# One tower of tokenizer, attention and experts: the second weights in long rows, small transfers on ScalarE's queue, part of w1 loaded early

## The chip, the cores and the metric

The kernel runs on one core of a Trainium2 chip. Its engines are TensorE (PE; the rows give its weight loads as PEld), VectorE (DVE), ScalarE (ACT), GpSimd (POOL) and SyncE (SP). Each has its own instruction stream, and they meet only through semaphores. Sixteen DMA engines move data; here transfers are issued by SyncE and by GpSimd, and after the change by ScalarE too. The metric is the device time of one execution in microseconds, the median of several.

## The reference, cut to what matters

Everything is fp32. 64 images give 1024 tokens of D = 192, 16 tokens an image.

```python
h = tokenizer(x)                              # shifts, patches of 16x16, layernorm, matrix (3840, 192)
h = h + attention(layernorm(h))               # within each image's 16 tokens
x = layernorm(h)                              # hn2 in the kernel
# spectral part: v = clip(x @ v_w + v_b); a = -2 + v - 1j; two recurrences d - 1/c along the 16 places
#   G = 1 / (d + e - a);  feats = (G.real, G.imag), clipped at 10
# experts: E = 8, F = 768, the best K = 2 of a softmax over x @ gate_w + gate_b, weights renormalized
h1 = gelu(einsum('bnd,edf->bnef', x, w1) + b1)      # tanh form
y = einsum('bnef,efd->bned', h1, w2) + b2
out = h + sum over e of comb[e] * y[e] + bk_scale * (feats @ out_w + out_b)
```

## The kernel before

The work goes through stages, and all of it is ordered by hand: each engine has one list of instructions with waits on semaphores.

- **Tokenizer, attention** (to about 80 us). Matmuls in fp32, or split in a high and a low part (fp32r). SyncE loads pixels and weights in 17 transfers and then the small parameters, without waits.
- **w1** (8 experts, 192 x 768) is held in two parts: rows 0 to 127 (w1al, w1ah) and rows 128 to 191, twice (w1bl, w1bh). SyncE loads the first part in four pairs of experts when the tokenizer's matmuls are done (t_sum, 36.7 us), the second in eight transfers of 384 KB when attention's values are made (pe_vg, 62.3 us): w1bh and the first pair of w1bl lie in memory that the tokenizer and attention use before. `high_w1(c)` on ScalarE copies an expert's part with the sign turned and rounded, 16 copies in all; after each two GpSimd adds the result to the loaded rows by an accumulating DMA, which leaves the low part.
- **hn2.** When the second layernorm is done, half by half, SyncE writes its 1024 rows to DRAM in two transfers of 384 KB (hn2_rows), from which rows are gathered later. Then it waits for the end of attention (pe_o, p_hb) and loads w2, one expert a transfer (576 KB): w2s overlies attention's tiles. Partition p of an expert's chunk c holds row c * 128 + p, so 768 bytes a run. After two experts SyncE waits for vT and moves it to v2 in two transfers of 2 KB each (the spectral part's v, two copies of 64 images x 16 places, written v<-vT in the rows); then six experts of w2.
- **Spectral part.** GpSimd waits for v2, makes `slope`, and runs `grow_chain`: 16 steps, one after another, three instructions each on GpSimd and two on VectorE, of which GpSimd does the first 9 (ON_POOL), 6 before and 3 behind its part of the routing table. VectorE does steps 9 to 15 and then `features`: products, a reciprocal and so on, to z; SyncE moves z into rows_last in two transfers.
- **Routing.** PE makes gate logits, VectorE the best two experts, each pair's slot, one-hot matrices of block (ohblk) and of offset (ohoff, 16 instructions, L1021) and the list of experts by block (emap). GpSimd multiplies ohblk by tile numbers (L444; it waits for v_blk), ScalarE by row numbers, PE turns it all into a table of tokens by slot in 16 matmuls, and VectorE reads it (L1036), makes gid and later the weights cw and comb. GpSimd gathers the rows of the first blocks, splits cw in three bf16 parts and makes three products (wtab, L502), from which PE makes the weights by slot.
- **Experts.** 20 blocks of 128 rows. For a block PE turns the gathered rows (`turn_x`), ScalarE makes high parts (`high_x`), VectorE low parts (`low_x`), PE multiplies by w1 in two halves of 384 columns (`up`), ScalarE does Gelu, PE turns the result in six 128 x 128 pieces (`turn_h`, into b2k and b3, read by `take_h`), and `down` multiplies by w2. Down of a block is issued behind up of the next. The result is scaled and added to the output by GpSimd's scatter. Before the loop PE makes `base`: four pairs of products of rows_last (comb, feats, ones) with last_w; VectorE adds them to hb, and SyncE writes hb to the output, on which the first scatter waits (d_base). The first two pairs stand ahead of the second block's up, the other two behind it, and PE waits for w2 (s_w2) ahead of the first block.

PE has `idle_work` between the stages, matmuls whose result nobody reads.

## Time and profile before

| what | value |
|---|---|
| median of 3 runs | 239.6 us (239.34 to 241.62) |
| the profiled execution, its own time | 240.22 us |
| its span | 238.4 us |
| PE, PE weight load, VectorE | 83%, 72%, 57% of the span |
| ScalarE, GpSimd | 40%, 37% |
| mean granted clock of PE | 0.922 |
| moved by DMA | 29.5 MB, mean 124 GB/s |

The span is from the first to the last record of the profile; 1.8 us of the execution's own time lie around it. Times in rows are microseconds from the span's start. A busy share is an average over stages; which engine sets the end of a stage is read from the chain of waits and from the timeline.

### The profile page before, as it was taken

To read this page: it belongs to the slowest core of one execution; us is meant where nothing else is said; L and a number is where in the kernel's file an instruction comes from. 1 tells how busy PE (TensorE), PEld (TensorE's weight loads), DVE (VectorE), ACT (ScalarE), POOL (GpSimd) and SP (SyncE) were. 2 spreads that over 40 slices of the span, in tenths; PEclk is the share of its full clock that TensorE was granted. 3 is DMA by queue.
4 is the path that set the end of the run, shared out by engine and by line. 5 is a ranking of instruction groups with operands and counts; after the bars stand their busy time and mean duration, and the time that the engine had idled before them with its cause. 6 is when DMAs were issued, how large, how long until landed. Compare 5 with 4: busy or idle time off the path is not lost.

```text
span 238.4 us, 4112 instructions
## 1 busy us (share of the span) xinstructions
PE 196.8 (83%) x1173; PEld 171.6 (72%) x1174; DVE 136.0 (57%) x440; ACT 94.7 (40%) x217; POOL 88.3 (37%) x117
## 2 busy tenths in 40 slices
PE   8999999769998779300874999999999999999830
PEld 8999984349877475100443999999999999999830
DVE  5899997994588835920692444454445444544500
ACT  2351442689986674100061224334333433343300
POOL 6000061155012014008673036465456545654250
PEclk9999999999999995955598599999999999999995
DMA  6999406936399999999211123322221232224100
GB/s 208 308 367 411 112 0 222 365 78 132 73 220 222 240 213 184 153 236 371 86 34 37 66 82 40 52 33 34 34 33 35 35 46 33 48 35 47 17 5 5
DMA packets 19491, 29.50 MB, mean 124 GB/s; under 512 B 3017, under 2 KB 14279, under 8 KB 19480
## 3 DMA queue, kind: packets, MB, share of 16 engines
q1 hardware_dynamic: 14632, 20.95, 28.7%
q0 software_dynamic: 4848, 8.41, 22.3%
q8 instruction: 6, 0.10, 0.2%
q14 instruction: 5, 0.04, 0.1%
HBM read 21.42 MB, written 3.54 MB: 105 GB/s over the span
## 4 chain that ended last, share of the span: by engine, by line
PE 47%; DVE 25%; DMA 10%; SPq 5%; issue 4%; POOL 3%; ACT 2%; DVEq 0%; POOLq 0%
PE psE L1426 16%; PE psT L1419 5%; DMA v<-vT 5%; PE psT L1406 4%; DVE early L764 3%; DMA attn<-in_mult_w_dram 3%; PE psT L1408 3%; PE psT L1413 3%; PE psT L1412 3%; PE psT L1407 3%; DVE early L778 3%; SPq L322 2%; DVE early L770 2%; DVE bn L842 2%; PE bank L1447 2%
## 5 line engine op out<-in xcount | busy, mean ns | idle before, releaser
L1426 PE MATMUL psE<-attn,qk 128*128 x240 | 43.4, 331 | 1.0 <-DVE qk L1101 1.0
L1426 PEld LDWEIGHTS psE<-attn,qk 128*128 128x128 f32 x240 | 38.5, 190 | 2.4 <-issue 1.5
L717 ACT ACTIVATE qk<-psT 128x384 f32<-128x384 f32 x40 | 19.2, 480 | 50.8 <-PE psT L1419 50.8
L1101 DVE COPY qk<-psT 128x384 f32<-128x384 f32 x40 | 20.5, 553 | 15.4 <-PE psT L1419 15.4
L1193 PE MATMUL psT<-early,X 128*128 128x193 f32 (+1 forms) x128 | 22.2, 327 | 0.0
L1193 PEld LDWEIGHTS psT<-early,X 128*128 128x128 f32 (+1 forms) x128 | 21.1, 190 | 0.0
L1406 PE MATMUL psT<-w1ah,xan 128*128 x40 | 18.0, 449 | 1.3 <-ACT xbh L714 1.2
L459 POOL DMA_INDIRECT xg<-hn_rows,cur x11 | 10.9, 991 | 18.3 <-DVE cur L1119 18.3
L1419 PE MATMUL psT<-cst,qk 128*128 128x128 f32 x120 | 17.0, 279 | 0.0
L1094 DVE SCALAR_TENSOR_TENSOR xal<-bank,xan 128x128 fp32r<-128x128 f32 x21 | 6.1, 292 | 17.6 <-ACT xbb L710 17.6
L534 ACT ACTIVATE early<-X 128x1024 f32<-128x1024 f32 (+1 forms) x8 | 8.5, 1057 | 18.9 <-DVE early L778 10.0
L1419 PEld LDWEIGHTS psT<-cst,qk 128*128 128x128 f32 x120 | 14.9, 144 | 0.7
L459 POOL DMA_INDIRECT xg<-hn_rows,gid x10 | 10.0, 1000 | 14.4 <-PE bank L1400 10.0
L1374 PE MATMUL psT<-shared 128*128 128x52 bf16 x16 | 0.9, 220 | 16.6 <-POOL shared L444 16.6
L479 POOL DMA_INDIRECT out_dram<-bw_sb,cur x7 | 11.1, 1586 | 8.3 <-DVE bw_sb L1114 3.3
L1408 PE MATMUL psT<-w1bl,xbh 66*128 x40 | 14.0, 349 | 0.0
L1413 PE MATMUL psT<-w1bh,xbb 128*128 x40 | 13.9, 347 | 0.0
L1412 PE MATMUL psT<-w1ah,xal 128*128 x40 | 13.8, 346 | 0.0
L1407 PE MATMUL psT<-w1al,xah 128*128 x40 | 13.8, 345 | 0.0
L479 POOL DMA_INDIRECT out_dram<-g_sb,cur x7 | 11.1, 1589 | 6.2 <-issue 3.2
L1374 PEld LDWEIGHTS psT<-shared 128*128 128x128 bf16 x16 | 0.7, 119 | 17.1 <-issue 17.1
L1173 PE MATMUL psT<-offb 128*128 128x512 bf16 x38 | 12.6, 484 | 0.0
(342 smaller groups left out, 447.2 us busy)
## 6 DMA issues: line engine op xcount, KB each, us to landing
attn<-in_w_dram SPq DMA_DIRECT2D x8, 576.0 KB, 8.8
X<-in_pixels_dram SPq DMA_DIRECT2D x6, 512.0 KB, 11.1
w1al<-in_w_dram SPq DMA_DIRECT2D x4, 768.0 KB, 8.1
w1al<-w1ah POOLq DMA_DIRECT2D x4, 768.0 KB, 10.4
w1bl<-in_w_dram SPq DMA_DIRECT2D x8, 384.0 KB, 8.3
attn<-in_mult_w_dram SPq DMA_DIRECT2D x6, 480.0 KB, 10.2
w1bl<-w1bh POOLq DMA_DIRECT2D x4, 384.0 KB, 12.3
X<-in_pixels_dram SPq DMA_DIRECT2D x2, 384.0 KB, 8.0
```

What stands on the lines that cost most here:

```text
L459: pool.indirect_dma_start(rows[:, :], None, hn2_rows, bass.IndirectOffsetOnAxis(index, 0)).then_inc(landed, 16)
L479: pool.indirect_dma_start(out, bass.IndirectOffsetOnAxis(index, 0), rows[:, :], None, bounds_check=last_row, oob_is_err=False, compute_op= ...
L717: act.activation(hg[:, part * FH:(part + 1) * FH], (b0, b1)[part][:, 0:FH], ACT.Gelu_apprx_tanh).then_inc(S["a_ge"], 1)
L1101: dve.tensor_copy(hT[:, 3 * part:3 * part + 3, :].rearrange("p c n -> p (c n)"), (b2k, b3)[part][:, 0:FH]).then_inc(S["v_hgT"], 1)
L1193: pe.matmul(tview[:, t // 2, t % 2, 0:D + 1], X[0:k, c, tok(t)], weff[0:k, c, :], start=(i == 0 and t % 2 == 0), stop=(i == CHUNKS - 1), s ...
L1406: pe.matmul(dst, xan[:, :], w1ah[:, bass.ds(e, 1), fs], start=True, stop=False)
L1407: pe.matmul(dst, xah[:, :], w1al.bitcast(F32R)[:, bass.ds(e, 1), fs], start=False, stop=False)
L1408: pe.matmul(dst, xbh[0:HI + 2, :], w1bl.bitcast(F32R)[0:HI + 2, bass.ds(e, 1), fs], start=False, stop=False)
L1412: pe.matmul(dst, xal[:, :], w1ah[:, bass.ds(e, 1), fs], start=False, stop=False)
L1413: pe.matmul(dst, xbb[:, :], w1bh[:, bass.ds(e, 1), fs], start=False, stop=True).then_inc(S[f"pe_up{part}"], 1)
L1419: mm = pe.transpose((b2k, b3)[part][:, (c % 3) * P:(c % 3 + 1) * P], hg[:, c * P:(c + 1) * P], ident)
L1426: mm = pe.matmul(b4[:, 0:D], hT[:, c, :], w2s[:, bass.ds(e * FC + c, 1), :], start=(c == 0), stop=(c == FC - 1))
```

## The change

- w2 is read with six neighbouring rows to a partition: partition p holds rows 6p to 6p + 5 of an expert, 4608 bytes in a run. So that the columns match, Gelu reads its half of 384 columns in the order (n c) and writes column 6n + c to piece c, place n.
- hn2's two transfers and v2's two are issued by ScalarE, in its own instruction stream, behind waits there. SyncE issues all of w2 as soon as attention is done.
- Three of the four pairs of w1's second part are loaded behind the small parameters, without a wait; the pair 0 stays where it was. ScalarE's copies and GpSimd's accumulating transfers go in the order of pairs 1, 2, 3, 0.
- GpSimd does 4 steps of the chain instead of 9, all before its part of the table, and no longer waits for VectorE's one-hots. VectorE does 4 to 11, then the first low part of x, 12 to 15, and features, with the second low part in between.
- PE's waits for comb, z and the four pairs of base products come behind the second block's up; VectorE adds all four within block 0. The wait for w2 stands ahead of the first down. Gate logits of three tiles, not two, stand ahead of the second half's turn.

```diff
-ON_POOL = 9
+ON_POOL = 4
...
             sp.dma_start(b1r[:, :], bias1).then_inc(S["d_b1"], 16)
+            def thin_weights(g):
+                for i in range(2):
+                    sp.dma_start(w1bl[i * HI:(i + 1) * HI, 2 * g:2 * g + 2, :],
+                                 w1[2 * g:2 * g + 2, LO:D, :].rearrange("e p f -> p e f")).then_inc(d_wb[g], 16)
+            for g in range(1, PAIRS):
+                thin_weights(g)
             sp.wait_ge(S["t_sum"], 1)
...
             sp.wait_ge(S["pe_vg"], 2)
-            for g in range(PAIRS):
-                for i in range(2):
-                    sp.dma_start(w1bl[i * HI:(i + 1) * HI, 2 * g:2 * g + 2, :],
-                                 w1[2 * g:2 * g + 2, LO:D, :].rearrange("e p f -> p e f")).then_inc(d_wb[g], 16)
-            for f in range(2):
-                sp.wait_ge(S["v_hnb"], f + 3)
-                sp.wait_ge(S["a_hn"], (f + 3) * (HALF - SPLIT))
-                sp.dma_start(hn2_rows[f * HT:(f + 1) * HT].rearrange("(t p) d -> p t d", p=P),
-                             hn[:, half[f], :]).then_inc(S["d_hn2"], 16)
+            thin_weights(0)
             sp.wait_ge(S["pe_o"], 2)
             sp.wait_ge(S["p_hb"], 2)
-            def second_weights(e):
-                sp.dma_start(w2s[:, e * FC:(e + 1) * FC, :],
-                             w2[e].rearrange("(c p) d -> p c d", p=P)).then_inc(S["s_w2"], 16)
-            for e in range(2):
-                second_weights(e)
-            sp.wait_ge(S["a_vT"], 1)
-            for d in range(2):
-                sp.dma_start(v2[d * IMAGES:(d + 1) * IMAGES, :],
-                             vT[:, :].rearrange("t (b n) -> t b n", n=PLACES)).then_inc(S["d_v"], 16)
-            for e in range(2, E):
-                second_weights(e)
+            for e in range(E):
+                sp.dma_start(w2s[:, e * FC:(e + 1) * FC, :],
+                             w2[e].rearrange("(p c) d -> p c d", c=FC)).then_inc(S["s_w2"], 16)
...
-            for g in range(PAIRS):
-                low_of_pair(w1bl[0:HI, 2 * g:2 * g + 2, :], w1bh[0:HI, 2 * g:2 * g + 2, :], E + 2 * g + 2)
+            for i, g in enumerate((1, 2, 3, 0)):
+                low_of_pair(w1bl[0:HI, 2 * g:2 * g + 2, :], w1bh[0:HI, 2 * g:2 * g + 2, :], E + 2 * i + 2)
...
-            grow_chain(0, 6)
+            grow_chain(0, ON_POOL)
...
-            pool.wait_ge(S["v_tabr"], TOP * TILES)
-            grow_chain(6, ON_POOL)
...
             take_weights(0)
-            high_w1(8)
-            high_w1(9)
+            high_w1(10)
+            high_w1(11)
...
             take_weights(1)
+            high_w1(12)
             for f in range(2):
                 deviation(f, f + 4)
                 act.wait_ge(S["v_nmr"], f + 3)
                 norm_rows(hb, f)
+                act.wait_ge(S["v_hnb"], f + 3)
+                act.wait_ge(S["a_hn"], (f + 3) * (HALF - SPLIT))
+                act.dma_start(hn2_rows[f * HT:(f + 1) * HT].rearrange("(t p) d -> p t d", p=P),
+                              hn[:, half[f], :]).then_inc(S["d_hn2"], 16)
                 if f == 0:
-                    high_w1(10)
-                    high_w1(11)
+                    high_w1(13)
...
-            for c in range(12, 2 * E):
+            for c in (14, 15, E, E + 1):
                 high_w1(c)
             act.wait_ge(S["pe_vT"], 1)
             act.activation(vT[:, :], b4[0:TILES, 0:P], ACT.Copy).then_inc(S["a_vT"], 1)
+            act.wait_ge(S["a_vT"], 1)
+            for d in range(2):
+                act.dma_start(v2[d * IMAGES:(d + 1) * IMAGES, :],
+                              vT[:, :].rearrange("t (b n) -> t b n", n=PLACES)).then_inc(S["d_v"], 16)
...
             def gelu(part):
-                act.activation(hg[:, part * FH:(part + 1) * FH], (b0, b1)[part][:, 0:FH],
+                rows = slice(part * FH // FC, (part + 1) * FH // FC)
+                act.activation(hg.rearrange("p (c n) -> p c n", c=FC)[:, :, rows],
+                               (b0, b1)[part][:, 0:FH].rearrange("p (n c) -> p c n", c=FC),
                                ACT.Gelu_apprx_tanh).then_inc(S["a_ge"], 1)
...
-            grow_chain(ON_POOL, PLACES)
-            features(lambda: low_x(0))
-            low_x(1)
-            for q in range(2):
-                add_base(q)
+            grow_chain(ON_POOL, 12)
+            low_x(0)
+            grow_chain(12, PLACES)
+            features(lambda: low_x(1))
...
                 if b == 0:
-                    for q in range(2, TILES // 2):
+                    for q in range(TILES // 2):
                         add_base(q)
...
-            gate_logits(range(2))
+            gate_logits(range(3))
             turn_rows(1, 4, b1, "pe_h2T")
-            gate_logits(range(2, HALF)).then_inc(S["pe_gate"], 1)
+            gate_logits(range(3, HALF)).then_inc(S["pe_gate"], 1)
...
             pe.wait_ge(S["d_bias"], 32)
-            pe.wait_ge(S["s_w2"], 16 * E)
             pe.wait_ge(S["v_emap"], 1)
...
-            pe.wait_ge(S["a_combT"], 2)
-            pe.wait_ge(S["v_sw"], 1)
-            pe.wait_ge(S["d_feat"], 32)
-            base(0)
-            base(1)
             e_down = pe.snap(last_expert, min_val=0, max_val=E - 1)
...
             turn_x(xg[0])
-            for q in range(2, TILES // 2):
-                pe.wait_ge(S["v_out"], q - 1)
+            pe.wait_ge(S["a_combT"], 2)
+            pe.wait_ge(S["v_sw"], 1)
+            pe.wait_ge(S["d_feat"], 32)
+            for q in range(TILES // 2):
+                if q >= 2:
+                    pe.wait_ge(S["v_out"], q - 1)
                 base(q)
             pe.wait_ge(S["v_hgT"], 2)
             pe.wait_ge(S["v_wslot"], 1)
+            pe.wait_ge(S["s_w2"], 16 * E)
             down(e_down)
```

## Rows read from the trace of the kernel before

**Rows 1.** The page's busy tenths in 40 slices, clock, DMA.

```profile
PE   8999999769998779300874999999999999999830
...
PEclk9999999999999995955598599999999999999995
DMA  6999406936399999999211123322221232224100
GB/s 208 308 367 411 112 0 222 365 78 132 73 220 222 240 213 184 153 236 371 86 34 37 66 82 40 52 33 34 34 33 35 35 46 33 48 35 47 17 5 5
```

**Rows 2.** Chain of waits in order of time: start, duration, what.

```profile
94.98 11.44 DMA v<-vT
...
112.87 0.90 POOL shared L444
...
126.08 2.47 DMA qk<-z
128.68 2.30 PE bank L1447 x8
...
136.19 1.49 PE bank L1447 x8
137.69 2.15 PE psE L1426 x12
```

**Rows 3.** Issues of v and hn2: ns shortest/median/longest, first and last start.

```profile
L330 SPq DMA_DIRECT2D v<-vT x2: 2667/2844/3022, 91.9 to 95.0; - x2
...
L316 SPq DMA_DIRECT2D hn_rows<-hn x2: 365/370/374, 81.2 to 85.6; - x2
```

**Rows 4.** DMA view of 85 to 115 us: queues; an issue, KB, us to landing.

```profile
q1 hardware_dynamic: 7449, 5.50, 61.8%
q0 software_dynamic: 375, 1.55, 42.0%
...
hn_rows<-hn SPq DMA_DIRECT2D x1, 384.0 KB, 9.9
```

**Rows 5.** Timeline of 79 to 126 us: start, duration, engine, line, operation.

```profile
79.45 0.20 ACT L554 ACTIVATE sd<-var 128x4 f32<-128x4 f32 x1 [1.41 <-DVE var L847]
...
91.20 0.27 ACT L690 ACTIVATE vT<-psE 8x128 f32<-8x128 f32 x1 [1.32 <-PE psE L1360]
...
98.76 2.69 DVE L1021 TENSOR_SCALAR shared<-offb,slotf 128x128 bf16<-128x128 bf16 x16 [0.16 <-DVE shared L1016]
...
102.52 0.16 DVE L1033 CAST emap<-emtf 1x26 int32<-1x26 f32 x1
...
107.29 0.23 POOL L429 TENSOR_TENSOR qk<-qk 128x19 f32<-128x19 f32 x1
...
114.75 0.21 DVE L1036 COPY tab<-psT 128x52 f32<-128x52 f32 x1 [12.07 <-PE psT L1374]
...
120.99 0.33 PE L1399 MATMUL bank<-cst,xg 128*128 128x128 f32 x1 [0.61 <-DMA xg<-hn_rows,gid]
...
121.95 2.81 POOL L502 TENSOR_TENSOR shared<-shared,cwb 128x416 bf16<-128x416 f32 x3
...
122.91 0.91 DVE L1085 TENSOR_SCALAR qk<-qk 64x3 f32<-64x3 f32 x1
...
124.27 0.34 PE L1413 MATMUL psT<-w1bh,xbb 128*128 x1
...
125.23 0.17 DVE L1089 TENSOR_SCALAR z<-z 64x32 f32<-64x32 f32 x1
```

**Rows 6.** VectorE's chain steps by source line: ns shortest/median/longest, first and last start.

```profile
L1069 DVE SCALAR_TENSOR_TENSOR qk<-qk,slope x7: 223/228/295, 118.0 to 120.9; 128x10 f32<-128x10 f32 x1, 128x9 f32<-128x9 f32 x1, 128x8 f32<-128x8 f32 x1, 128x7 f32<-128x7 f32 x1
```

**Rows 7.** Timeline of one block in the loop.

```profile
148.01 0.47 ACT L717 ACTIVATE qk<-psT 128x384 f32<-128x384 f32 x1
...
149.81 0.82 PE L1419 MATMUL psT<-cst,qk 128*128 128x128 f32 x6
```

**Rows 8.** Timeline of attention: VectorE's reduce with a step.

```profile
73.14 1.04 DVE L925 TENSOR_REDUCE ct<-attn 128x64 f32<-128x512 f32 x1
```

## The prediction

> **What bounds the kernel now.** Read the page's slices first [rows 1]: each is 5.96 us, counted from 0. From slice 23 on (137 us) PE is at 9, at full clock: a loop over 20 blocks of 128 rows that is bound by PE. Slices 17 and 18 (101 to 113 us) are the opposite: PE is at 0, its clock granted at 0.5, while the DMA engines are full. The chain of waits says why [rows 2]: a transfer of 4 KB, v<-vT, is waited for from 94.98 us to 106.42; then GpSimd works alone up to 113.77; then PE makes the table of tokens (read by VectorE at 114.75 [rows 5]), and after VectorE's weights, features and z (landed 128.55) and PE's base products, the first matmul of the second layer, down, starts at 137.7. From there to the end (238.4 - 137.7 = 100.7 us) every block looks like the one before; I take that piece as unchanged. So the question is how early the first down starts.
>
> The tile v shows the cause of the wait [rows 3]: vT is ready at 91.47 [rows 5], but SyncE spends 2.8 us on each of its two issues, which a free queue does in 0.37 (the hn2 rows), since the transfers of hn2 and two of w2 are still ahead in the same queue.
>
> **Step 1, v lands.** On ScalarE's queue only hn2 stands ahead of it. Bounds: z, two like transfers on a quiet machine, lands 3.15 us after VectorE's last operation (125.40 to 128.55 [rows 2, 5]), so 91.5 + 3.1 = 94.6 is the earliest; the latest is where it lands now, 106.4. In between: the second hn2 transfer took 9.9 us from its issue at 85.6 [rows 3, 4], to 95.5, with other queues busy, and v stands behind it again. I take 96. That w2 now runs beside it in another queue, begun at about 80 instead of 86 (SyncE no longer waits for hn2), need not hold it up: between 85 and 115 us the two queues moved 7449 packets of some 740 bytes and 375 of some 4130 [rows 4], a ratio nearer to equal bytes than to equal packets, so small packets aren't counted one against one large.
>
> The Trainium skill speaks against this step. In "DMA: Bandwidth & Descriptors", section "Issuing engines are not separate DMA queues", it says that DMAs of all issuing engines run on the same 16 DMA engines and interleave, so that another queue saves only the time of issuing. What that would give is the first rival below.
>
> **Step 2, the table.** From v's landing GpSimd makes slope (to 107.29, 0.9 with the start), then steps of the chain, six in 107.29 to 112.87, so 0.93 us each, then its half of the table operand, 0.90 [rows 2, 5]. With four steps: 96 + 0.9 + 3.7 + 0.9 = 101.5. VectorE's 16 one-hot operations end at 101.45, its block list at 102.68 [rows 5]; it reads PE's table only after that. So with no interference the reading moves from 114.75 to 102.7. But GpSimd's chain now lies beside VectorE's one-hots, which it never did. What they cost each other: while GpSimd ran its three products at 121.95 (0.94 each), a 64x3 TENSOR_SCALAR of VectorE took 0.91 us [rows 5], as long as GpSimd's instruction. Lower bound nothing, 102.7; upper bound: all one-hots wait until GpSimd is done, 101.5 + 2.7 + 1.2 = 105.4. I take 104.5, nearer to the upper end, as that row is a wait for a whole instruction. **Gain 114.75 - 104.5 = 10.2 us.**
>
> **Step 3, from the table to the first down.** Before, counted from the reading of the table at 114.75: VectorE's chain from +3.2, first turn of gathered rows +6.2, both halves of the first up end at +9.7, base products from +13.9 (PE waits for z), first down +22.9 [rows 2, 5, 6]. After, on the same count:
> - The turn stays at +6.2. VectorE runs 8 steps before the low part of x, (120.9 - 118.0)/6 = 0.48 each [rows 6], 0.5 for the wider ones: 3.2 + 4.0 = 7.2, in time, as that part ran at 122.2 (+7.4) before. But GpSimd's three products (2.8 us, at about +5.5) now fall on the chain instead of on the features. There they made an operation of 0.2 us into 0.91, and the next as long: 1.4 us. Bounds 0 and 2.8; I take 1, so up ends at +10.7.
> - Then without waiting for z: turn, weight table, second up, six transposes, turn. About 3.8 us at full clock, and 0.4 for ScalarE's high parts: +14.9.
> - z: the low part done at +8.8, four steps 1.9, features with the second low part 2.9 (121.1 to 125.4 before [rows 5, 6], less the 1.4 that they waited for GpSimd), landing 3.1: +16.7. PE waits 1.8 us, where it waited 3.1.
> - Four pairs of base products, 1.49 for two at full clock [rows 2]: 3.0, then down at +19.7. **Gain 22.9 - 19.7 = 3.2 us**, half of it because no work is left in the slice at half clock (131 to 137 [rows 1]).
>
> **Parts at nothing.** *w1's second part early*: six transfers of 384 KB, 2.36 MB, some 6.5 us at the 367 GB/s of a slice of loads, go behind the small loads; the DMA digits are 4 and 0 from 24 to 36 us [rows 1], so they are through before w1's first part, which starts in slice 6. If they were not, each microsecond over would delay ScalarE's first high parts of w1 by as much. *w2 in long rows*: its last bytes are asked for at the first down, at about 124; they were in by 115 and start earlier. The rewrite of its rows has no bearing on the time while that cover stands. *Order on ScalarE*: one copy of w1 goes into an idle of 1.41 before 79.45 [rows 5]; the two hn2 issues (0.37 each) take the place of copies that go. If the v issues stall ScalarE 2.8 us each as they did SyncE, its exponentials move to about 99, and their reader comes at 105 or later. *Three gate tiles before the turn*: 0.4 us moved into a wait as long. *Gelu in w2's order*: it reads PSUM in steps of six words; the row of before is 0.47 contiguous [rows 7]. The nearest row with a step, VectorE's reduce with a step of 16 words over 512 elements in 1.04 us [rows 8], is some 1.5 times what I see for contiguous operands. In the loop the second Gelu ends at 148.48 and PE asks at 149.81 [rows 7]: 1.33 us for the growth of both, so each may go to 1.13. Bounds 0.47 and 0.8: nothing either way.
>
> **Sum.** 10.2 + 3.2 = 13.4 us off the profiled execution, 240.2 to 226.8. That execution lies 0.6 above the median of the runs, 239.6. Forecast 226.2.
>
> **The rivals.**
> *v lands late.* If hn2 and v share the engines packet by packet with w2's long rows and GpSimd's accumulating transfers, they are through only when those are. From 80 us the work left is 4.7 MB of w2, 0.8 of hn2, 1.2 accumulated: 6.7 MB at the 213 to 371 GB/s of the slices since 66 us that are full of transfers [rows 1], ends between 98 and 111; take 103. Then the table is read at 103 + 0.9 + 3.7 + 0.9, and PE's table 0.9 (113.77 to the reading at 114.75), 109.4, five late: 231. For it: the long queue of rows 3. Against: the byte ratio of rows 4. By the Trainium skill's section named above this is the case. Chance 0.2.
> *No mutual waiting.* VectorE and GpSimd do not hold each other up, the table is read at 102.7 and the 1 us in step 3 falls away: 223.5. For it: the chain's short steps leave gaps. Against: the 0.91. Chance 0.16.
> *The clock falls again.* After PE's idle time before 128.68 the granted clock was 0.5 (1.2 GHz) for slice 22 [rows 1]. If the 1.8 us do the same, four bases cost 4.6 instead of 3.0 (2.30 for two [rows 2]) and the down and up behind them some 2 more: 230. Chance 0.1.
> *Slower: Gelu becomes the bound of the loop.* If the step of six words costs more than 1.13 us per Gelu, every block grows by twice the excess, 19 times: it eats the 13.4 us at 1.13 + 13.4/38 = 1.48 us, 3.1 times the row of before; at 2.0 us the time is 226 + 33 = 259. For it: no row shows ScalarE reading PSUM in such steps. Against: 1.5 times in rows 8. Chance 0.04. The Trainium skill's page "SBUF — State Buffer", section "Door 1: The DMA port swizzle", says that PSUM is served in lines of two fp32 words and that non-contiguous access slows matmuls much; it gives no figure for ScalarE, and no row here tests it.
>
> **How the numbers follow.** The forecast itself, 224.5 to 229, has 0.5. From 222.5 (no waiting, 223.5, and a microsecond to spare) to 232 (late v, 231, and one more) lie eight in ten. A kernel like this can be told from no change at about 1%, 2.4 us. All cases but the last are faster by more: 0.95, with 0.01 kept back for what I don't see; within 1% 0.02 (Gelu at some 1.4 us); slower 0.03.
>
> **What would show it.** v's landing at 95 to 97; the one-hots stretched beyond 2.7 us; the table read at 104 to 105; z landing before PE is at its base products or 2 us after; the first down at 124; 100.7 us from there to the end. Wrong if v lands after 100, if Gelu takes over 1.1 us, or if another transfer (the last accumulated parts of w1, the bias rows) becomes what PE waits for before the first up at 111.

## The result, and the profile after

| | median | runs | range |
|---|---|---|---|
| kernel before | 240.57 us | 20 | 239.33 to 242.83 |
| changed kernel | 240.49 us | 20 | 235.64 to 243.08 |

The medians agree within 0.1 us, and the spans of the two traces within 0.4 (238.0 against 238.4). The ratio, which leaves out every execution more than 1.5% above its kernel's fastest (13 of the changed kernel's 20, its profiled one of 239.86 us among them, and none of the kernel before), is 0.989, 95% interval 0.984 to 0.993. So the change gained 1.1% by the ratio and nothing by the medians, where 5.6% was forecast. The table of the experiments gives both, with the number of runs in each ratio; a trace is read here for where its stages lie.

The slices of the page after, against [rows 1]:

```profile
PE   8999999878999779900759899999999999999830
...
PEclk9999996799999995685597979999999999999995
DMA  6999999865056999991001222222221232323100
GB/s 201 311 375 409 209 224 258 336 144 117 19 132 132 177 215 340 264 272 69 18 18 37 83 73 36 49 33 36 32 33 35 38 43 33 49 35 45 17 5 5
```

The hole of PE is still at slices 17 and 18, and the DMA engines are full up to it. In slices 4 and 5 (24 to 36 us) they are now busy, at 209 and 224 GB/s. The chain of waits shows both stages:

```profile
36.35 7.90 DMA w1al<-in_w_dram
...
96.26 12.63 DMA v<-vT
...
113.49 0.90 POOL shared L435
...
130.11 2.23 DMA qk<-z
132.48 1.53 PE bank L1443 x8
134.01 1.56 PE bank L1443 x8
135.58 3.16 PE psE L1422 x12
```

v lands at 96.26 + 12.63 = 108.89, later than before (106.42 [rows 2]). The timeline of the same trace:

```profile
44.28 1.58 ACT L554 ACTIVATE w1ah<-w1al 128x768 fp32r<-128x768 f32 x2 [5.83 <-DMA w1al<-in_w_dram]
45.98 0.18 DVE L850 RECIPROCAL rstd<-sd 128x4 f32<-128x4 f32 x1 [3.08 <-ACT sd L542]
...
94.69 0.27 ACT L682 ACTIVATE vT<-psE 8x128 f32<-8x128 f32 x1 [2.31 <-PE psE L1357]
94.99 2.20 ACTq L685 DMA_DIRECT2D v<-vT  x2
102.23 2.69 DVE L1019 TENSOR_SCALAR shared<-offb,slotf 128x128 bf16<-128x128 bf16 x16
109.07 0.27 POOL L430 TENSOR_SCALAR slope<-v 64x16 f32<-64x16 f32 x1 [13.46 <-DMA v<-vT]
115.37 0.21 DVE L1034 COPY tab<-psT 128x52 f32<-128x52 f32 x1 [9.21 <-PE psT L1371]
120.35 2.82 POOL L490 TENSOR_TENSOR shared<-shared,cwb 128x416 bf16<-128x416 f32 x3
120.43 0.83 DVE L1066 TENSOR_TENSOR qk<-qk 128x11 f32<-128x11 f32 x1
121.29 0.92 DVE L1067 SCALAR_TENSOR_TENSOR qk<-qk,slope 128x11 f32<-128x11 f32 x1
122.46 0.74 DVE L1067 SCALAR_TENSOR_TENSOR qk<-qk,slope 128x10 f32<-128x10 f32 x1
132.48 3.10 PE L1443 MATMUL bank<-last_w,qk 11*128 11x192 f32 x16 [0.95 <-DMA qk<-z]
```

Three things answer to [rows 5]. vT is copied 3.5 us later (91.20 before), because ScalarE's first copy of w1, called the split below since it splits off the high part, waits for its transfer until 44.28 (41.08 in the trace before). The square root sd, which VectorE's reciprocal needs, stands behind it in ScalarE's list: 3.08 us of idle in the attention. The table is read at 115.37 (114.75 before). From there to the first down it is 135.58 - 115.37 = 20.2 us (22.9 before).

Why w1's first part comes later, by windows (columns behind the five engines' busy times: granted clock, DMA share, GB/s):

```profile
28.00:32.00 4.00, 3.70 (x23) 3.40 (x22) 3.93 (x10) 3.04 (x6) 0.00 (x0) 1.00 1.04 215
...
34.00:36.00 2.00, 2.00 (x19) 2.00 (x18) 0.52 (x2) 0.00 (x0) 1.84 (x3) 1.00 1.04 224
36.00:38.00 2.00, 1.76 (x11) 0.97 (x12) 1.20 (x7) 0.52 (x3) 0.99 (x3) 0.89 0.97 177
...
42.00:44.00 2.00, 2.00 (x6) 0.48 (x5) 0.83 (x7) 0.00 (x0) 0.00 (x0) 0.50 1.00 382
```

The early transfers, which write 64 partitions each, fill the engines at 215 to 224 GB/s and are not through at 36.35, when the first part is issued; that part, 128 partitions, moves at 382. The granted clock of 0.50 (1.2 GHz), which this trace has from 38 to 44 us, is not the cause: in e3, e5 and e16 it is 1.00 there, and the split starts at 44.5 all the same. The same 64-partition transfers had that rate in the kernel before (slices 11 and 12 of [rows 1], 220 and 222), where the forecast should have looked for it:

```profile
65.00:70.00 5.00, 5.00 (x31) 3.93 (x30) 3.77 (x9) 4.41 (x9) 0.35 (x1) 1.00 1.06 229
```

And on ScalarE's queue the rows of hn2 took longer than on SyncE's: 11.1 and 18.7 us for the two transfers, where the second took 9.9 before [rows 4]. The second, issued at 88.1, landed at 106.8, and v, behind it in the same queue, 2 us later. By the issues of the DMA view (median us to landing, 9.0 before):

```profile
hn_rows<-hn ACTq DMA_DIRECT2D x2, 384.0 KB, 14.9
```

### The profile page after: what moved, and what is told of

Its sections match the earlier page's. It is cut to its first block, busy times and chain, and to the rows that moved or that the text cites. A ratio compares the mean times of both kernels' runs of the same rounds, so it can differ in the third digit from the quotient of the medians.

```text
span 238.0 us, 4107 instructions
## 1 busy us (share of the span) xinstructions
PE 201.0 (84%) x1173; PEld 174.2 (73%) x1174; DVE 137.8 (58%) x450; ACT 94.8 (40%) x217; POOL 83.9 (35%) x102
## 4 chain that ended last, share of the span: by engine, by line
PE 48%; DVE 24%; DMA 14%; issue 4%; POOL 3%; ACT 2%; SPq 1%; ACTq 1%; DVEq 0%; POOLq 0%
PE psE L1422 16%; DMA v<-vT 5%; PE psT L1415 5%; PE psT L1402 3%; DMA w1al<-in_w_dram 3%; DVE early L762 3%; DMA attn<-in_mult_w_dram 3%; PE psT L1404 3%; PE psT L1408 3%; PE psT L1403 3%; PE psT L1409 3%; DVE early L776 3%; DVE early L768 2%; DVE qk L1067 2%; DVE bn L840 1%
## 5 line engine op out<-in xcount | busy, mean ns | idle before, releaser
L1422 PE MATMUL psE<-attn,qk 128*128 x240 | 44.4, 336 | 1.0 <-DVE qk L1099 1.0
L1422 PEld LDWEIGHTS psE<-attn,qk 128*128 128x128 f32 x240 | 39.3, 193 | 2.4 <-issue 1.5
L447 POOL DMA_INDIRECT xg<-hn_rows,cur x11 | 10.9, 988 | 18.3 <-DVE cur L1117 18.3
L1415 PE MATMUL psT<-cst,qk 128*128 128x128 f32 x120 | 16.4, 273 | 0.0
L467 POOL DMA_INDIRECT out_dram<-bw_sb,cur x7 | 11.1, 1585 | 8.3 <-DVE bw_sb L1112 3.3
L467 POOL DMA_INDIRECT out_dram<-g_sb,cur x7 | 11.1, 1588 | 6.2 <-issue 3.2
L375 POOL DMA_DIRECT2D w1al<-w1ah x4 | 3.7, 917 | 23.6 <-ACT w1ah L554 23.3
## 6 DMA issues: line engine op xcount, KB each, us to landing
attn<-in_mult_w_dram SPq DMA_DIRECT2D x6, 480.0 KB, 10.3
```

What stands on the lines that cost most here:

```text
L447: pool.indirect_dma_start(rows[:, :], None, hn2_rows, bass.IndirectOffsetOnAxis(index, 0)).then_inc(landed, 16)
L467: pool.indirect_dma_start(out, bass.IndirectOffsetOnAxis(index, 0), rows[:, :], None, bounds_check=last_row, oob_is_err=False, compute_op= ...
L1415: mm = pe.transpose((b2k, b3)[part][:, (c % 3) * P:(c % 3 + 1) * P], hg[:, c * P:(c + 1) * P], ident)
L1422: mm = pe.matmul(b4[:, 0:D], hT[:, c, :], w2s[:, bass.ds(e * FC + c, 1), :], start=(c == 0), stop=(c == FC - 1))
```

## The experiments

All traces in one table. "Split" is the start of ScalarE's first copy of w1; "wait" is the piece of the chain from about the start of v's second issue to its landing; "down" is the first one, by the chain of waits (the timeline has it up to 0.1 us sooner). Medians are over all runs; a ratio is to runs of the kernel before that were taken beside the experiment.

| run | split | vT | wait | v lands | table read | down | median us | ratio to before | runs in ratio |
|---|---|---|---|---|---|---|---|---|---|
| before | 41.08 | 91.20 | 11.44 | 106.42 | 114.75 | 137.69 | 240.57 | |  |
| changed | 44.28 | 94.69 | 12.63 | 108.89 | 115.37 | 135.58 | 240.49 | 0.989 [0.984, 0.993] | 7 of 20 |
| e1 | 41.23 | 91.38 | 18.58 | 111.53 | 118.01 | 139.82 | 244.75 | 1.022 [1.014, 1.029] | 4 of 4 |
| e2 | 42.80 | 93.46 | 7.28 | 102.31 | 108.90 | 133.13 | 237.93 | 0.984 [0.979, 0.989] | 7 of 10 |
| e3 | 44.55 | 95.46 | 10.72 | 107.75 | 114.23 | 134.82 | 238.12 | 0.988 [0.980, 0.997] | 4 of 4 |
| e4 | 40.67 | 91.35 | 11.21 | 105.34 | 113.63 | 136.60 | 239.81 | 0.997 [0.992, 1.001] | 8 of 10 |
| e5 | 44.57 | 94.86 | 13.64 | 110.07 | 106.88 | 135.19 | 237.14 | 0.986 [0.975, 0.996] | 3 of 4 |
| e6 | 42.05 | 92.51 | 13.21 | 107.29 | 104.55 | 126.41 | 233.19 | 0.973 [0.966, 0.980] | 3 of 4 |
| e7 | 45.60 | 96.90 | | early | 108.95 | 130.78 | 229.93 | 0.953 [0.946, 0.961] | 4 of 5 |
| e8 | 43.46 | 93.50 | 1.9 | 96.9 | 105.36 | 126.82 | 228.88 | 0.950 [0.940, 0.960] | 3 of 4 |
| e9 | 43.80 | 93.84 | 8.72 | 104.12 | 110.60 | 132.14 | 237.67 | 0.987 [0.980, 0.993] | 3 of 4 |
| e10 | 42.49 | 92.34 | | not waited for | 104.18 | 128.93 | 236.26 | 0.972 [0.964, 0.979] | 2 of 4 |
| e11 | 40.87 | 91.91 | | not waited for | 103.94 | 126.75 | 232.76 | 0.967 [0.961, 0.974] | 4 of 4 |
| e12 | 40.48 | 90.96 | | not waited for | 102.93 | 122.81 | 233.50 | 0.971 [0.965, 0.977] | 4 of 4 |
| e13 | 44.54 | 95.25 | 9.84 | 106.16 | 114.44 | 137.37 | 239.36 | 0.992 [0.987, 0.997] | 4 of 4 |
| e14 | 41.07 | 91.00 | 9.44 | 101.52 | 108.02 | 130.17 | 234.12 | none formed | 1 of 4 |
| e15 | 40.84 | 92.15 | | not waited for | 104.18 | 126.60 | 230.58 | 0.956 [0.953, 0.960] | 6 of 6 |
| e16 | 44.47 | 95.15 | 11.37 | 108.08 | 114.57 | 135.99 | 238.10 | 0.990 [0.982, 0.998] | 4 of 6 |
| e17 | 42.87 | 93.85 | 8.55 | 103.47 | 110.14 | 131.77 | 236.16 | 0.982 [0.974, 0.990] | 5 of 6 |

**e1: w1's second part late again.**

```diff
-            for g in range(1, PAIRS):
-                thin_weights(g)
...
-            thin_weights(0)
+            for g in (1, 2, 3, 0):
+                thin_weights(g)
```

> The changed kernel with all four pairs of w1's second part loaded where the kernel before loads them (after pe_vg), in the new order of pairs; the computation is whole. Theory A (the six early transfers, which run at about 225 GB/s where w1's first part runs at 380 to 400, are still moving when w1's first part is issued and push it back): pair 0 of w1's first part is there by about 41 us instead of 44.25, the split at L554 starts at about 41.1 instead of 44.3, vT is copied about 2.5 us earlier than 94.7. Against it, the eight transfers now move between 60 and 75 us, beside nothing that waits for them. What the end does depends on v: if the small transfers on ScalarE's queue still wait among w2's packets, v lands about 12 us after its issue, so at 104 to 107, and the time is 2 to 3 us below that of the changed kernel, about 234 to 237. Theory B (the half rate costs nothing, the later vT is only the clock in the gate logits): L554 still waits until about 44 for its transfer, and the time is that of the changed kernel within 0.5%.

The first half of theory A holds: the split is back at 41.23 and vT 3.3 us earlier. The end was wrong, for A and for B: 2.2% slower than before. v waits 18.58 us,

```profile
92.95 18.58 DMA v<-vT
```

and the rows ahead of it 23.8 us in the median:

```profile
hn_rows<-hn ACTq DMA_DIRECT2D x2, 384.0 KB, 23.8
```

The transfers that no longer run in the tokenizer are issued from 62.6 us on instead, and the engines are then busy throughout from 64 to 110 us; the changed kernel leaves them idle from 70 to 72 and nearly so to 74, and is through at 108. v lands behind all of it. So the early load costs the attention 3 us and is worth more than that: 3.3% in the changed kernel by the ratios (0.989 against 1.022), 1.8% by the medians and by the first down (4.2 us sooner). Without it the rest of the change loses 2.2%.

**e2: w2 issued after v.**

```diff
+            sp.wait_ge(S["d_v"], 32)
             for e in range(E):
                 sp.dma_start(w2s[:, e * FC:(e + 1) * FC, :],
```

> The changed kernel with one wait more on SP: no transfer of w2 is issued before v has landed (d_v at 32); the computation is whole. Theory A (v's two transfers of 64-byte packets share the engines with w2's packets, so that they are held while w2 lasts): the normalized rows land within 5 us of their issue, v lands 2 to 3 us after its last issue of about 97.2, at 98 to 100; the table is read at 106 to 108, since the one-hots of VectorE now fill the time until about 106; w2 moves from 99 to about 113 and is through before the first down at about 126 to 128, so that the time is 229 to 233. Theory B (v is late because its packets are slow by themselves, 2048 packets of 64 bytes, or because ScalarE issues it late): v lands later than 104 all the same, the table is read after 111, w2 ends after 120, and the time is between that of the changed kernel and 2% more.

Between the two. The rows land in 4.7 us and v 6.6 us sooner than in the changed kernel, but not at 98 to 100: with no byte of w2 moving it still waits 7.28, and the time is above A's. (Each of v's two transfers is 4.0 KB in the DMA view, 64 rows of 64 bytes, not 2 KB and not a share of 2048 packets.) The chain, and windows of this trace before and after v's landing:

```profile
95.03 7.28 DMA v<-vT
...
96.00:98.00 2.00, 2.00 (x8) 1.31 (x8) 0.77 (x4) 1.32 (x3) 0.00 (x0) 0.50 1.00 98
...
106.00:108.00 2.00, 0.00 (x0) 0.03 (x1) 0.00 (x0) 0.00 (x0) 1.67 (x5) 0.50 1.01 399
```

From 96 to 98 only GpSimd's accumulating transfers move beside v itself, and the engines are fully busy at 98 GB/s; at 106 w2 fills them as much at 399. Of this factor of four, about two goes with accumulating from SBUF, where w2 comes from DRAM, and about two with the 64 partitions: the accumulating transfers of w1's first part, 128 partitions, fill the engines of the changed kernel at 200 to 214 GB/s from 48 to 52 us,

```profile
48.00:50.00 2.00, 1.68 (x10) 0.86 (x8) 1.97 (x6) 1.73 (x4) 0.00 (x0) 1.00 1.01 214
```

and plain loads to 64 partitions ran at 215 to 229. e2 gains little because w2, held back, now delays the first gathered rows (the gather is issued at 110.05, they are there at 117.1).

**e3 and e4: the length of w2's rows.** e3 is the changed kernel with rows of 768 bytes, e4 the kernel before with rows of 4608, Gelu's order to match.

```diff
-                             w2[e].rearrange("(p c) d -> p c d", c=FC)).then_inc(S["s_w2"], 16)
+                             w2[e].rearrange("(c p) d -> p c d", p=P)).then_inc(S["s_w2"], 16)
```

> The changed kernel with w2 loaded again in rows of 768 bytes, and Gelu writing in the order of before; all else as changed; the computation is whole. Theory A (between two queues the engines change over packet by packet, whatever a packet's size, so that long w2 rows take most of the bytes and the small packets of v wait): with w2 in packets of a sixth of the size the normalized rows and v get about half of the time, v lands at 97 to 101 instead of 108.9, the table is read at about 106 to 109, and the time is 230 to 234. Theory B (what counts is the number of bytes of w2 left, or the way of v itself): v lands at 106 to 110 as in the changed kernel, and the time agrees with it within 1%. Gelu's own mean is 479 or 480 ns in either order.

> The kernel before with w2 read in six neighbouring rows a partition (4608 bytes) and Gelu writing in that order; nothing else is changed; the computation is whole. Theory A (packet by packet): in the kernel before, v and w2 are on one queue but for the first two experts, so v waits for what is ahead of it; with long rows the normalized rows and v come a little sooner or at the same time, v lands between 100 and 107 instead of 106.4, the time is between 233 and 240. Theory B (long rows move no sooner, Gelu's scattered read costs): Gelu's mean rises above 0.50 us, and the time is that of the kernel before or up to 1% more.

Theory B holds in e3: v at 107.75, the time that of the changed kernel by the ratio. In e4 no time moves beyond the interval. v lands 1.1 us sooner both times, with short rows in e3 and with long ones in e4, so what packets w2 is cut into is not what holds v; but the rows ahead of v do land sooner in e3, in 10.3 us instead of 14.9. The long rows, by themselves, neither gain nor cost anything clear. Gelu takes 479 or 480 ns in the mean of 40 in all traces of this study, read in steps of six words or contiguously.

**e5 and e6: GpSimd's product ahead of its wait for v; then the whole chain on VectorE.**

```diff
+            pool.wait_ge(S["v_blk"], 1)
+            pool.tensor_tensor(tabr[:, :, 1, :], ohblk[:, :, :], ...
             pool.wait_ge(S["d_v"], 32)
             grown(pool.tensor_scalar(slope[0:IMAGES, :], v2[0:IMAGES, :], -2.0, None, ALU.add))
...
-ON_POOL = 4
+ON_POOL = 0
```

> The changed kernel with GpSimd's product for the slot table (L435) moved ahead of its wait for v (d_v), so that the table no longer stands behind v; the computation is whole. Theory A (the table is late only because GpSimd's queue makes it wait for v): the product runs right after VectorE has made the block indicators, at 102 to 103, the table is read at 105 to 107 instead of 115.4, the first gathered rows land with the end of w2 at 109 to 111, and the set of the first base moves from 132.5 to 126 to 129, now set by v's own way through the chain to z; the time is 233 to 236 by the interval's middle, 2 to 4 us under the changed kernel. Theory B (what ends last is v's way to z, through 16 steps and two transfers, whenever the table comes): z lands at 131 or later and the time agrees with the changed kernel within 0.5%.

> As the run before, and all sixteen steps of the chain on VectorE (ON_POOL 0), whose step takes 0.45 us against 0.92 us of GpSimd's; the computation is whole. Theory A (v's way to z is on the path once the table is early, and GpSimd's products for the weights no longer fall on VectorE's chain because they can run at 107 to 112): v at 109, sixteen steps in 7.5 us, the features in 3 us, z issued at 120 and landed at 122.5; the second up ends at 118 to 120, base runs at 122.5, the first down at 125 to 127, and the time is 228 to 231. Theory B (the gathered rows or the clock take the place): first down at 129 or later, the time 232 or more.

In e5 the table is early and nothing is gained:

```profile
106.88 0.19 DVE L1034 COPY tab<-psT 128x52 f32<-128x52 f32 x1
...
110.15 0.27 POOL L435 TENSOR_SCALAR slope<-v 64x16 f32<-64x16 f32 x1 [6.75 <-DMA v<-vT]
...
116.59 1.10 POOL L447 DMA_INDIRECT xg<-hn_rows,gid  x1 [2.09 <-issue]
```

The row numbers were ready at 107.7, the gather is issued at 116.59: it stands in GpSimd's list behind the wait for v and behind the four steps. Theory A had forgotten that. In e6 the steps are gone from GpSimd, the gather goes out at 109.69, 2.4 us after v, and the first down moves to 126.41, as A had it; the time, 2.7% off the kernel before, is B's.

**e7 and e8: v early.** e7 loads v2 from eight rows of the constants, issued at 39 and 40 us (not at 55 to 65, as expected); e8 is e2 without the four accumulating transfers of w1's second part. So neither computes the reference's values; they ask for the time alone.

```diff
+            for d in range(2):
+                sp.dma_start(v2[d * IMAGES:(d + 1) * IMAGES, :],
+                             cst[0:TILES, 0:P].rearrange("t (b n) -> t b n", n=PLACES)).then_inc(S["d_v"], 16)
```

```diff
-            for i, g in enumerate((1, 2, 3, 0)):
-                low_of_pair(w1bl[0:HI, 2 * g:2 * g + 2, :], w1bh[0:HI, 2 * g:2 * g + 2, :], E + 2 * i + 2)
+            pool.wait_ge(S["a_hi"], 2 * E)
```

> The changed kernel with v2 loaded between 55 and 65 us from eight rows of the constants instead of from vT, so that the chain, z and with it the base rows have other values; it asks what the changed kernel would do if v came early. Theory A (the prediction's steps after v hold): GpSimd's product waits for the indicators only, the table is read at 104.5 to 106.5, z lands before the second up is done, base follows at full speed without waiting, and the time is 224 to 228, as predicted for an early v. Theory B (w2, still moving until about 109, holds the gathered rows, or the clock falls, so that an early v gives less): first gathered rows later than 110, first down after 128, the time 230 or more.

> As the run in which w2 waits for v, and the four accumulating transfers of GpSimd that take the high part off w1's second part are left out, so that this part enters the products too large. Theory A (the 5 us that v still needed beyond 2.3 us there were spent among the accumulating transfers, which kept the engines at a busy share of 1.0 and 98 GB/s until 101): with them gone v lands 2 to 3 us after its second issue, at 97 to 99, the normalized rows within 3 us. Theory B (v's own 128 packets of 64 bytes, or ScalarE's queue, are slow by themselves): v still takes 5 us or more from its second issue. Time under A: v 3 to 4 us sooner moves the table only to 105 to 106, where the one-hots end, and the gathered rows still share with w2, so 232 to 236.

e8, with v where theory A had it, and a time below A's 232 to 236:

```profile
93.80 1.89 ACTq L685 DMA_DIRECT2D v<-vT  x2
...
97.01 0.28 POOL L430 TENSOR_SCALAR slope<-v 64x16 f32<-64x16 f32 x1 [2.71 <-DMA v<-vT]
...
100.82 3.39 DVE L1019 TENSOR_SCALAR shared<-offb,slotf 128x128 bf16<-128x128 bf16 x16 [0.15 <-DVE shared L1014]
...
105.36 0.19 DVE L1034 COPY tab<-psT 128x52 f32<-128x52 f32 x1
```

v lands 3.2 us after vT's copy is done at 93.77 (SyncE, which waits for it too, issues at 96.93); the normalized rows took 2.5. So, with w2 held back, the accumulating transfers alone made the difference between 1.9 and 7.28 in the column "wait". The changed kernel without them, but with w2 ahead of v, was not run. With v early both kernels run at 0.950 to 0.953, that is 228 us where before is 239.6: near what the changed kernel would do without its late v, though e8 also spares the engines the accumulating work. (e7's trace has the table at 108.95, later than A's 104.5 to 106.5, since its whole attention ran late, with vT at 96.90, and the first down at 130.78, as B had it; its time lies just above A's.)

**e9, e14, e16, e17: which queue.** e9: rows on SyncE (the second half behind four experts), v alone on ScalarE's queue. e14: rows, two experts, v, six experts on SyncE, as before. e16: both rows on SyncE ahead of w2, v alone on ScalarE's. e17 is e14 again.

```diff
+            row_copy(0)
             sp.wait_ge(S["pe_o"], 2)
...
             for e in range(E):
+                if e == 4:
+                    row_copy(1)
```

> The changed kernel with the normalized rows issued on SP again, the first half ahead of w2, the second after four of its experts, so that ScalarE's queue carries nothing but v; the computation is whole. Theory A (one packet of ScalarE's queue moves for each packet of the others, so v waits for the row packets ahead of it in its own queue and for 8 packets a DMA engine of its own): without the rows ahead, v takes 8 turns of 0.4 to 0.7 us, lands 4 to 7 us after its second issue, at 100 to 104, the table is read at 108 to 111 instead of 115.4, and the time is 1.5 to 3% under the changed kernel, 231 to 236. Theory B (what holds v is the work of the accumulating transfers and w2 as such, whatever stands ahead in its own queue): v lands after 106 and the time agrees with the changed kernel within 1%.

> The changed kernel with hn2 and v issued by SyncE in the order of the kernel before (hn2, two experts of w2, v, six experts); all else as changed; the computation is whole. Theory A (ahead of v stand two experts instead of a share with all eight, and the accumulating transfers): v lands at 102 to 106 instead of 108.9, the table is read at 108 to 112, and the time is 1 to 2% under the changed kernel. Theory B (v comes with the end of the accumulating transfers and w2, whichever queue has it): v lands at 107 to 110, and the time agrees with the changed kernel within 1%.

> The changed kernel with both row transfers of hn2 on SP ahead of all of w2, so that w2 starts at about 86 instead of 82, and v alone on ScalarE's queue; the computation is whole. It differs from the run with v alone only in the place of the second row transfer, and from the run with rows and v on SP only in v's queue. Theory A (v's own queue is indifferent; what matters is that the rows are not ahead of v among all of w2): v lands 7 to 9 us after its second issue, as in both, and the time is that of the run with rows and v on SP. Theory B (v gains by standing ahead of six experts in SP's queue): v lands later than there by 1 us or more, and the time is 1% or more above it.

> The run with rows and v on SP once more, five rounds beside the run above, since its single interval could not be formed and its trace had w1's first part 2 to 3 us sooner than other traces with three pairs early. Theory A (the route by itself takes 2 to 3% off the kernel before): ratio 0.965 to 0.98 again, wherever the split at L564 starts in this trace. Theory B (the earlier w1 there was chance, and the gain with it): the split starts at 43 or later, the table is read at 110 or later, and the ratio is 0.98 to 0.99.

v alone in its queue waits 8.72 (e9: it lands at the edge of A, the time is B's) and 11.37 (e16, nearer to B), on SyncE behind two experts 9.44 and 8.55; by the ratios the time of e9 and e16 is that of the changed kernel. e14 looked like 2 to 3% under the changed kernel, but its trace had the split 3 us earlier than most; in e17 the split is at 42.87, the table at 110.14 and the ratio 0.982, near theory B. The intervals of e17 and of the changed kernel overlap: the move to ScalarE's queue cost 0.7% by the ratios (1.8% by the medians), perhaps nothing, and no run shows that it gained. Where the rows stand ahead of v on ScalarE's queue and w2 has long rows (changed, e1, e5, e6), v lands 0.6 to 1.4 us after the engines have gone quiet; in e9, e14, e16 and e17 it lands 4 to 7 us before, and in e3, where short w2 rows let the rows ahead through sooner, 3.6 before. This speaks for the rows ahead. But e14 and e17, the same kernel, differ by 0.9 us in "wait", and e9 and e16, which differ only in the place of the second row transfer, by 2.7: how much is w2 and how much the rows can't be split from these runs.

**e13: the early load alone**, in the kernel before, with the same lines as in the diff of the change.

> The kernel before with three pairs of w1's second part loaded in the tokenizer, and ScalarE's and GpSimd's order of pairs to match; hn2, v, w2, the chain and base stay as before; the computation is whole. Theory A (the early load takes 2.4 MB out of the full stretch from 62 to 113 us; this is the part of the change that gains, since the changed kernel without it was 3.3% slower, and the move of the rows and v to ScalarE's queue is the part that loses): attention 3 us later, but v lands at 103 to 105 instead of 106.4 and w2 is in by 110, and the time is 0.5 to 2% under the kernel before. Theory B (it only pays beside the new queues): the attention's 3 us pass through to the end, v lands at 107 or later, and the time is 0 to 2% over the kernel before.

0.8% faster: within A's range. But v lands at 106.16, not at 103 to 105: the attention's delay eats what the freed engines give.

**e10, e11, e12, e15: a version in which nothing waits for v.** e10: e9, and GpSimd issues product and gathers first; slopes and chain are VectorE's. e11: e10 with two pairs early instead of three. e12: e11 with base behind the first down. e15: e11 with the first low part of x after step 5 of the chain, not 12.

```diff
-            pool.wait_ge(S["d_v"], 32)
-            grown(pool.tensor_scalar(slope[0:IMAGES, :], v2[0:IMAGES, :], -2.0, None, ALU.add))
...
+            dve.wait_ge(S["d_v"], 32)
+            link(dve.tensor_scalar(slope[0:IMAGES, :], v2[0:IMAGES, :], -2.0, None, ALU.add))
...
-            for g in range(1, PAIRS):
+            for g in (1, 2):
                 thin_weights(g)
...
-            grow_chain(ON_POOL, 12)
+            grow_chain(ON_POOL, 5)
             low_x(0)
-            grow_chain(12, PLACES)
+            grow_chain(5, PLACES)
```

> As the run before, and nothing of GpSimd waits for v: its product and the two gathers come first, v's slopes and all sixteen steps are VectorE's, after the expert weights; the computation is whole. Theory A (in the changed kernel v held the table and the gathers only through GpSimd's queue): gathers issued at 105 to 107, first rows landed at 108 to 110, z landed at 119 to 122, first down at 122 to 125, time 225 to 229. Theory B (the gathered rows wait among w2's packets, or the clock at 1.2 GHz holds the first products): first rows after 111, first down after 126, time 230 or more.

> As the run before, with only two pairs of w1's second part loaded in the tokenizer (1.57 MB, about 7 us at 220 GB/s, so through by 34 instead of 37.5) and the other two after pe_vg; the computation is whole. Theory A (three pairs early hold w1's first part back by 3 us): pair 0 of w1's first part has landed by 41.5, the attention and all after it run 2 to 3 us earlier, and the time is 1% lower, 223 to 227. Theory B (the later pairs push the accumulating transfers and w2 back by as much, as when all four were late): the split at L554 starts by 41.5, but w2 and the rows are later, and the time is the same within 0.5% or worse.

> As the run before, with the eight base rows moved behind the first down, so that TensorE does not wait for z ahead of it; the computation is whole. Theory A (1 to 3 us of waiting for z stand ahead of the first down): the first down starts when the second up is done, base follows without a wait, and the time is 1 to 3 us lower, 221 to 225. Theory B (base's place is indifferent, the wait moves behind the first down, or the output rows written later hold the first scatter): within 0.5% of the run before.

> The run with two pairs early, no wait of GpSimd for v and all steps on VectorE, with the low part of the first block's x after the fifth step instead of the twelfth; the computation is whole. Theory A (TensorE stood from 112 to 115.4 for that low part): the first up's last products start 2 to 3 us sooner, the second up ends 2 us sooner, base then waits for z, which comes 0.6 us later, and the time is 0.5 to 1.5 us lower, 230 to 232. Theory B (z sets the start of base anyway): the same within 0.5%.

e10 has the table at 104.18 and the gather at 105.96, as A said, but the first down at 128.93, as B said: TensorE now waits for the low part of x, which VectorE's twelve steps delay, and from 128 to 132, where the down lies, the granted clock is 0.50 (1.2 GHz). e11 brings the split to 40.87; the interval of its ratio overlaps e10's. In e12 the first down is 4 us sooner than in e11 and the time no better:

```profile
122.81 2.21 PE L1426 MATMUL psE<-attn,qk 128*128 x12 [1.34 <-DVE qk L1103]
...
132.14 1.63 POOL L472 DMA_INDIRECT out_dram<-g_sb,sid  x1 [8.94 <-DMA out_dram<-hb]
```

The first scatter waits 8.94 us for the output rows that now come later, the granted clock is 0.50 (1.2 GHz) from 130 to 134, and the second down starts at 134.53, in e11 at 133.19. e15 is the fastest version that computes the whole, 4.4% under the kernel before:

```profile
104.18 0.19 DVE L1035 COPY tab<-psT 128x52 f32<-128x52 f32 x1
...
105.97 1.06 POOL L452 DMA_INDIRECT xg<-hn_rows,gid  x1 [5.26 <-DVE gid L1038]
...
110.70 0.29 DVE L1096 SCALAR_TENSOR_TENSOR xal<-bank,xan 128x128 fp32r<-128x128 f32 x1
...
126.53 3.90 PE L1426 MATMUL psE<-attn,qk 128*128 x12
```

The low part comes at 110.70 instead of 114.77, but the first down lies where it lay in e11. The runs are 1.1% better all the same; where that lies one trace each does not show.

## Why the prediction was wrong, point by point

The forecast was 226.2 us, the range 222.5 to 232.0; the ratio makes it 0.989 x 239.6 = 237.0, the medians no change. In the profiled execution, which the sum put at 226.8, the misses add up: the table is read 10.9 us later than forecast (115.37 against 104.5), from table to first down it took 0.5 more and from there to the end 1.7 more. That makes 239.9, and 239.86 was measured.

- **Step 1 failed: "I take 96".** v landed at 108.9, and the late table follows from it: with 0.9 + 3.7 + 0.9 + 0.9 behind it, the forecast's own terms, the table is read at 115.3. The lower bound was sound: with nothing in the way v lands 3.2 us after vT's copy (e8), as z did (3.15). What was wrong was the choice between the bounds, and the two reasons for it. The 9.9 us of hn2's second transfer were read as a property of hn2; beside all of w2 they became 18.7, and on SyncE's queue ahead of w2, with the early load, a transfer took 4.9 and 4.8 in the median (e16, e17). And the totals of two queues [rows 4] were read as a rule of sharing. Their 5.50 MB are w2's 4.7 and the rows' 0.8: in a window in which both queues finish, such totals are what the program asks for, however the engines are shared. The runs put these causes in place of the step, counted from its lower bound of 94.6: 3.5 us of a later vT; 5.4 of the accumulating transfers (from vT's copy to v 8.6 us in e2, 3.2 in e8); and 5.3 of w2 ahead of v (13.9 in the changed kernel, 8.6 in e2), by itself and through the rows that it holds up, which are not separated. Each is a difference of single traces.
- **The rival "v lands late" was the right mechanism, with one term of its sum mis-sized.** It took the work left from 80 us as 6.7 MB at 213 to 371 GB/s, the slices "that are full of transfers", through at 103, time 231. But slices 15 and 16 [rows 1] are as full, at 184 and 153 GB/s, and were left out. Accumulated bytes are not like others: 98 GB/s with the engines full (e2). By e2's two rates the 1.2 MB accumulated take 12 us and the other 5.5 MB 14 at 399 GB/s; this estimate ends at 106, and the engines were through at 108. The Trainium skill's "DMA: Bandwidth & Descriptors", section "Issuing engines are not separate DMA queues", says that a further issuing engine saves only the time of the issue; e9 and e16 agree, with v alone in its queue and still 8.7 and 11.4 us away.
- **Step 2** stood on step 1. In the changed kernel the waiting of VectorE and GpSimd for each other never came, since the one-hots were done before v landed (2.69 us from 102.23). In e8, with v early, they take 3.39; with GpSimd's product alone beside them 3.32 (e5), so the chain's steps cost next to nothing. The table is read 105.36 - 100.82 = 4.5 us after they start, where the forecast has 104.5 - 98.76 = 5.7 and, with no waiting, 3.9: the term of 1.8 us measured 0.6.
- **Step 3 was right**: 20.2 us from table to first down, 19.7 forecast; z landed at +17.0, where +16.7 was forecast, and the four pairs of base products took 3.1, forecast 3.0. Two terms inside it were off. GpSimd's products cost VectorE's chain more than the 1 us taken: 0.83, 0.92 and 0.74 for operations of 0.17 and 0.23, 1.9 together, within the bounds of 0 to 2.8; the rest of the way to z was shorter by most of that, which is luck. PE's wait for z was 0.95 instead of 1.8, since the second up and the turn behind it, with a granted clock of 0.50 from 127 to 129 us, ended at +16.2 instead of +14.9.
- **The clock** came in half of what the third rival had. PE waited 0.95 us and ran the four pairs at full clock (3.1 us, not its 4.6); then the granted clock fell to 0.50 (1.2 GHz) for most of 136 to 140 us. The first down's twelve matmuls take 3.16 us against 2.15 [rows 2], and the last piece is 238.0 - 135.6 = 102.4 instead of 100.7.
- **"w1's second part early" at nothing was wrong twice.** The rate was taken from 128-partition loads (367 GB/s); at 215 to 224 the six transfers take 11 us instead of 6.5 and still move when w1's first part is issued at 36.35, and vT is 3.5 us late. The Trainium skill's "SBUF — State Buffer", section "Door 1: The DMA port swizzle", names a reason: "DMA bandwidth depends on how many of the 16 SBUF ports your partitions reach", and by its table 64 neighbouring partitions reach half; the 229 GB/s in the trace before agrees. In the thirteen traces with three pairs early the split starts at 41.1 to 45.6, in the six others at 40.5 to 41.2, and in all nineteen vT is copied 49.8 to 51.3 us after it. And what the load frees in the stretch before v was not counted at all: in the changed kernel 3.3% by the ratios and 1.8% by the medians (e1), in the kernel before 0.8% (e13).
- **Long rows, Gelu, ScalarE's order** at nothing: right (e4; 479 against 480 ns; vT at 91.38 in e1, which has the new order, against 91.20).
- Given an early v, the sum would nearly have held: e7 and e8 give 228, 11 us of the 13.4.

## What to carry to other kernels

A small transfer on a free queue is not on a free machine: before promising its landing, list what every queue still has to move at that moment, and price accumulating transfers and transfers to half the partitions by their own rows, not by bytes at the rate of the big loads. When a late datum holds a stage, look first at who really needs it: here v held the gathers only because GpSimd's list had its wait ahead of them, and taking the chain behind that wait out of the list (e6) and then the wait itself (e10, e11, e12, e15) gave 2.7 to 4.4%, where sending v another way among the same transfers (e2, e9, e16, e17) gave 1.0 to 1.8%. When you price a full stretch, use all of its slices: the two slow ones that the rival left out held the accumulating transfers. And a load moved out of a full stretch can be worth more than the delay that it causes where it goes: here 4.2 us of the first down (e1) for 3 us of attention.

## What the runs showed of the hardware that was not expected

- GpSimd's accumulating transfers between two tiles in SBUF, 64 partitions by 6144 bytes, keep the DMA engines fully busy at 98 GB/s, a quarter of w2's 399; over 128 partitions at 200 to 214.
- Two transfers of 4 KB waited 7.3 to 18.6 us for engines that were busy with others, and 1.9 us when they were not.
- Gelu reading PSUM in steps of six words costs nothing: 479 ns against 480.
